# One 64-column accumulation per group in place of two 32-column ones in the second pass of a graph layer

### Which function is being tuned?

```python
total = jnp.concatenate([atom_src, atom_dst, nbr_fea], axis=1)
total = batch_norm(total @ W_full + b_full, bn1_g, bn1_b)
filter_fea, core_fea = jnp.split(total, 2, axis=1)
nbr_msg = jax.nn.sigmoid(filter_fea) * jax.nn.softplus(core_fea)
atom_update = jax.ops.segment_sum(nbr_msg, edge_dst, num_segments=N)
```

### What does the change do?

Both halves of a group now use the base of its first half. The one-hots are 64 columns wide instead of 32; a group's eight matmuls form one accumulation of 64 columns instead of two of 32 columns with four matmuls each; VectorE makes one addition of 64 columns per group, so two per pair instead of four, each with one base address read instead of two.

```diff
-            ps_s = [psum(f"ps_s{q}", [F + 1, 2, WINH], st) for q in range(4)]
+            ps_s = [psum(f"ps_s{q}", [F + 1, WIN], st) for q in range(4)]
-            hot2 = sb("hot2", [P, 2, 2, SLOTS, WINH], fp32, st)
+            hot2 = sb("hot2", [P, 2, 2, SLOTS, WIN], fp32, st)
...
-                                                iota_w[:, 0:WINH].unsqueeze(1).to_broadcast([P, nu * SLOTS, WINH]),
-                                                rel_all[:, ds(2 * k, nu), :, :].rearrange("p u h s -> p (u h s)").unsqueeze(2).to_broadcast([P, nu * SLOTS, WINH]),
+                                                iota_w[:, :].unsqueeze(1).to_broadcast([P, nu * SLOTS, WIN]),
+                                                rel_all[:, ds(2 * k, nu), :, :].rearrange("p u h s -> p (u h s)").unsqueeze(2).to_broadcast([P, nu * SLOTS, WIN]),
...
-                            firsts = [v.value_load(base_i[0:1, ds(4 * k + 2 * u + h, 1)], min_val=0, max_val=N - 1) for h in range(2)]
-                            for h, first in enumerate(firsts):
-                                q = 4 * k + 2 * u + h
-                                if h == 0:
-                                    v.wait_ge(summed, 2 * k + u + 1)
-                                if late(q, 1):
-                                    v.wait_ge(added, q)
-                                window = agg[0:F + 1, ds(first, WINH)]
-                                nc.vector.tensor_tensor(window, window, ps_s[2 * (r % 2) + u][:, h, :], ALU.add).then_inc(added, 1)
+                            first = v.value_load(base_i[0:1, ds(4 * k + 2 * u, 1)], min_val=0, max_val=N - 1)
+                            v.wait_ge(summed, 2 * k + u + 1)
+                            if late(2 * k + u, 1):
+                                v.wait_ge(added, 2 * k + u)
+                            window = agg[0:F + 1, ds(first, WIN)]
+                            nc.vector.tensor_tensor(window, window, ps_s[2 * (r % 2) + u][:, :], ALU.add).then_inc(added, 1)
...
-                                                    base_bc[:, :, :].unsqueeze(3).to_broadcast([P, NG, 2, 4]), ALU.subtract).then_inc(rels, 1)
+                                                    base_bc[:, :, 0:1].unsqueeze(3).to_broadcast([P, NG, 2, 4]), ALU.subtract).then_inc(rels, 1)
...
-                                pe.wait_ge(added, 4 * k + 2 * u - 6)
+                                pe.wait_ge(added, 2 * k + u - 3)
                             for s in range(SLOTS):
-                                done = nc.tensor.matmul(ps_s[2 * b + u][:, s // 4, :], msg[:, 2 * b + u, s, :], hot2[:, b, u, s, :],
-                                                        start=(s % 4 == 0), stop=(s % 4 == 3))
+                                done = nc.tensor.matmul(ps_s[2 * b + u][:, :], msg[:, 2 * b + u, s, :], hot2[:, b, u, s, :],
+                                                        start=(s == 0), stop=(s == SLOTS - 1))
```

More of the change, by code:

```diff
@@ L801, in build_gnn @@
             ps_m = [psum(f"ps_m{q}", [P, 4, P], st) for q in range(4)]
-            ps_s = [psum(f"ps_s{q}", [F + 1, 2, WINH], st) for q in range(4)]
+            ps_s = [psum(f"ps_s{q}", [F + 1, WIN], st) for q in range(4)]
             rel_all = sb("rel_all", [P, NG, 2, 4], fp32, st)
-            hot2 = sb("hot2", [P, 2, 2, SLOTS, WINH], fp32, st)
-            sums = WindowSums("b", st, agg, F + 1, ps_s[0][:, :, :].rearrange("p h w -> p (h w)"))
+            hot2 = sb("hot2", [P, 2, 2, SLOTS, WIN], fp32, st)
+            sums = WindowSums("b", st, agg, F + 1, ps_s[0][:, :])
             sig_r, soft_r, msg_t_r = sem("sig_r"), sem("soft_r"), sem("msg_t_r")
```

### Where does the old version spend its time?

How to read it: one execution, slowest core, us unless ns; L and a number is a source line. 1 busy time by engine, 2 the same in 40 slices (tenths; PEclk the granted TensorE clock), 3 DMA queues, 4 the chain that set the end, 5 groups by cost and what they waited for, 6 DMA issues and landing times. The chain is left out here.

```text
span 1634.1 us, 28235 instructions
## 1 busy us (share of the span) xinstructions
PE 1386.0 (85%) x5915; PEld 736.2 (45%) x5915; DVE 1071.0 (66%) x3311; ACT 669.7 (41%) x944; POOL 954.4 (58%) x877
## 2 busy tenths in 40 slices
PE   1389999999999999999999999996289989930799
PEld 1333333333333333333333333332089989920566
DVE  7166766776676777777667766774366566548883
ACT  0133433443343344443333434442486576113462
POOL 5377777777777777777777777773065635310000
PEclk9999999999998999999999999997575575555888
DMA  1355554555554555555545544552665574011000
GB/s 53 84 126 124 134 125 124 132 131 132 128 131 108 132 132 132 131 132 132 131 125 132 132 125 125 125 131 70 271 240 199 200 245 164 1 42 40 1 10 11
DMA packets 246300, 197.88 MB, mean 121 GB/s; under 512 B 185520, under 2 KB 193367, under 8 KB 239847
## 3 DMA queue, kind: packets, MB, share of 16 engines
q1 hardware_dynamic: 191303, 117.74, 25.6%
q10 hardware_dynamic: 29088, 52.97, 10.6%
q0 software_dynamic: 25856, 26.53, 7.8%
HBM read 140.14 MB, written 56.99 MB: 121 GB/s over the span
## 5 line engine op out<-in xcount | busy, mean ns | idle before, releaser
L436 POOL DMA_INDIRECT Z<-h_tab,idx x808 | 800.9, 991 | 274.5 <-issue 257.6
L582 PE MATMUL ps_tot<-hot_t,B_win 64*128 64x512 f32 x404 | 388.1, 1092 | 0.0
L470 DVE TENSOR_SCALAR hot_key<-iota_key,key 128x800 bf16<-128x800 int16 x808 | 357.5, 442 | 0.0
L619 PE MATMUL ps_cnt<-hot_key,hot_lo 128*128 128x416 bf16 (+1 forms) x1616 | 337.8, 370 | 0.0
L619 PEld LDWEIGHTS ps_cnt<-hot_key,hot_lo 128*128 128x128 bf16 x1616 | 164.9, 107 | 305.5 <-issue 222.2
L542 ACT ACTIVATE ZT<-ps_z 128x512 f32<-128x512 f32 x202 | 110.1, 594 | 374.7 <-PE ps_z L589 339.5
L594 PE MATMUL ps_tot<-ZT,w_edge 128*128 128x512 f32 x404 | 204.7, 630 | 39.3 <-ACT ZT L542 38.5
L469 DVE TENSOR_SCALAR hot_lo<-iota_lo,lo_f 128x128 bf16<-128x128 int16 x808 | 221.6, 274 | 2.2
L497 DVE BATCH_NORM_STATS2 stats<-tot 128x512 f32 (+1 forms) x200 | 138.6, 693 | 128.0 <-ACT tot L557 124.7
L557 ACT ACTIVATE tot<-ps_tot 128x512 f32<-128x512 f32 x202 | 120.7, 597 | 234.1 <-PE ps_tot L582 234.1
L549 ACT ACTIVATE count<-ps_cnt 128x416 f32 (+1 forms) x404 | 183.7, 509 | 79.1 <-DVE ps_cnt L482 58.2
(11 more groups left out here) (166 smaller groups left out, 994.3 us busy)
## 6 DMA issues: line engine op xcount, KB each, us to landing
total_d<-tot ACTq DMA_DIRECT2D x202, 256.0 KB
ring<-total_d SPq DMA_DIRECT2D x50, 1024.0 KB, 5.1
Z<-in_edge_attr SPq DMA_DIRECT2D x201, 128.0 KB
d_row<-in_dst SPq DMA_DIRECT2D x100, 256.0 KB
Z<-h_tab,idx POOLq DMA_INDIRECT x808
B_win<-b_tab SPq DMA_DIRECT2D x101, 32.0 KB
idx<-in_src SPq DMA_DIRECT2D x100, 4.0 KB
dst_at<-in_dst SPq DMA_DIRECT2D x100, 4.0 KB
```

The source lines that it names most:

```text
L436: pool.indirect_dma_start(Z[:, u, s, 0:F], None, h_tab[:, :], bass.IndirectOffsetOnAxis(ap=idx[:, u, s:s + 1], axis=0)).then_inc(gathered[ ...
L470: done = nc.vector.tensor_scalar(hot_key[:, h, s, :], iota_key[:, :], key[:, u, 1, 4 * h + s:4 * h + s + 1], None, ALU.is_equal)
L582: return nc.tensor.matmul(ps_tot[h][:, :], B_win[:, place, :], edges, start=False, stop=stop)
L619: last = nc.tensor.matmul(ps_cnt[h][k][:, :, :], hot_lo[:, h, s, :], hot_key[:, h, s, a0 * WINH:b0 * WINH], start=(s == 0), stop=(s == 3))
```

### What were the times without the change?

| | before |
|---|---|
| median time | 1638.12 us |
| the profiled execution, its time and its span | 1635.95 us, 1634.1 us |
| TensorE matmul, busy | 1386.0 us (85%) |
| TensorE weight load, busy | 736.2 us (45%) |
| VectorE, busy | 1071.0 us (66%) |
| ScalarE, busy | 669.7 us (41%) |
| GpSimd, busy | 954.4 us (58%) |

### What was predicted before the run?

TensorE at 1.2 GHz bounds the second pass at 5.2 us a pair; at the upper clock VectorE and the feed do at about 4.1, 0.8 less over 50 pairs: 40 us less, 1598 us, range 1572 to 1645.

### Did it help?

Change in run time: -4.6%.

The changed kernel takes 1562.85 us (median of 4 runs, 1558.68 to 1566.29) against 1636.73 us for the kernel before, run beside it. The ratio is 0.9535, with a 95% interval of 0.9484 to 0.9585: about 74 us less. In two experiments the executions of one kernel lay up to 4% apart, and their ratios go by the fastest of them alone, which each place states.

A forecast was written before the change was run, and what follows sets the result against it.

The forecast's parts named there:

- The weight load is the limit of a sum record, and 64 streamed columns nearly hide under it: TensorE's sum matmuls, second pass: weight load takes about 115 ns a record at 1.2 GHz; doubling the stream adds almost nothing.
- The denser stream brings the upper clock in most of the pass: TensorE, second pass: upper clock level expected in most of it; the larger term, 40 us less.
- The gap between the additions is two address reads, so halving them saves 0.6 us: VectorE, before a pair's second addition: gap of 1.28 and 1.26 us read as address reads, about 0.6 us less.
- The one-hot grows by 0.5 us, the additions shrink by 0.6: VectorE, per pair: one-hot from 0.68 to about 1.2 us; two additions from 0.51 to about 0.22 us, twice a pair.
- VectorE and the feed hold a pair at 4.1 us: Second pass at the upper clock: VectorE and the feed limit it at about 4.1 us a pair, 0.8 less.
- The strongest way that I gave to the other side: TensorE: stream and load don't overlap at 1.2 GHz, 1.7 us more a pair, about 1705 us; chance of slower 0.15.

### Why the prediction got the direction and not the size

I forecast 1598 us, 40 us less, in a range down to 1572; it became 1562.85, about 74 us less. **The main cause is TensorE's clock, and behind it VectorE's shorter round.** In the second pass the granted clock rose from 0.59 to 0.98, which lifted TensorE's limit of 5.2 us a pair; VectorE then set the pace, at 3.44 us a step instead of 4.92. Neither alone is worth the whole. The wider stream alone raised the clock to 0.92 and took 1619.26 us beside 1648.53 before, a ratio of 0.9833. VectorE's round shortened alone, by moving its address reads ahead while 32 columns were streamed, took 1648.87 beside 1648.2, and the clock was 0.58 even in its shortest execution. The changed kernel cut back to 32 streamed columns, with all that the change saves on VectorE, took 1651.07 beside 1648.53 (ten executions from 1600.48 to 1659.06; the three fastest give 0.9802). The whole change: 0.9535.

**The weight load is the limit of a sum record, and 64 streamed columns nearly hide under it: right.** At 2.4 GHz 32 records took 2.08 us with 64 columns and 2.05 with 32. At 1.2 GHz 2 us held 21 records with either width. The runs show that the stream's width is not the limit; that the weight load is was not tested by itself.

**The denser stream brings the upper clock in most of the pass: right.** With 64 streamed columns the second pass ran at 0.92 and 0.98, with 32 at 0.50 to 0.59, under VectorE's old program as under the new one. It did not prevent every drop: with only the stream widened the clock was 0.50 from 1198.5 to 1200.5 us, after a gap of 2.67 us in TensorE's work, and 1.00 again from 1202 us, while in the kernel before, after a gap of 2.15 us, it was 0.50 from 1230 to 1310 us. How busy TensorE's records look did not tell it: with the changed kernel cut back to 32 streamed columns, TensorE was busy 262.44 of 265 us in the profiled execution, at 0.50; with only the stream widened it was busy 163.75 of 228 us, at 0.92. The Trainium skill, "TensorE: Matmul & The Clock Gate", section "What's actually happening", says that a monitor sets the clock by how busy the array has been. Where busy is read as the busy share of the records, these two windows go the other way, and the measurement decides: records without a gap did not hold the upper level here.

**The gap between the additions is two address reads, so halving them saves 0.6 us: the first half held, the second is the step that failed, and the largest part of the miss.** The gap fell from 1.27 to 0.21 us, 1.06 instead of 0.6. What removed it was not the smaller number of reads: the changed kernel with all reads put back took 1561.66 us, a ratio of 0.9459 to the kernel before, with the same gap of 0.21 us. It was their place in VectorE's program. In the kernel before, the second addition of a group waits for the first, and the next group's reads stand behind it; they start when VectorE has nothing else to do. The changed kernel has one addition per group, so its reads stand ahead of that wait and can run under the copies. Moving both reads of a group behind it brought the gap to 1.43 us and the time to 1630.02 us; moving all four of a pair ahead, in the kernel with only the stream widened, brought the gap from 1.26 to 0.20 and the time from 1619.26 to 1598.21.

**The one-hot grows by 0.5 us, the additions shrink by 0.6: right.** Between 1190 and 1360 us the one-hot's mean went from 1277 to 1783 ns. Two additions of together 0.51 us became one of 0.20 to 0.22, twice a pair.

**VectorE and the feed hold a pair at 4.1 us: wrong, 3.44.** The difference, 0.66 us over 51 steps, is 34 us, the whole miss. 0.46 us of it is the gap above (1.06 less 0.6). The other 0.2 us lies in the value that the sum started from: 4.1 us after a saving of 0.7 means a round of 4.8 us before, for which the prediction gives no row, and the run with only the stream widened, which kept VectorE's old program, took 4.56 us a step. The feed did not set the pace: loads, ScalarE and GpSimd kept up with 3.31 us a pair (322 GB/s and GpSimd busy 18.0 of 20 us from 1270 to 1290).

Of the way from before to after, the stream accounts for 251.0 to 232.5 us of the pass, and the place of the reads, on top of it, for 212.4. The last step, to 175.2, was not taken apart by a run: four additions become two, and the one-hot grows, so that it can cover the 0.78 us that four reads had left open ahead of the first addition. Fewer reads are not what it took, as the changed kernel with all reads put back was no slower. The strongest way that I gave to the other side, stream and load in sequence at the low clock, did not occur: the records came as close together with 64 columns as with 32.

### What carries over to other kernels?

Look at the granted clock where an engine seems saturated: a TensorE whose records leave no gap may be at half its clock, as it was here, and a wider stream that adds nothing to the time of a record can then make it faster while it computes more. When one engine's limit falls, the next engine's round is the price, so work it out from the same trace before forecasting. Put reads of an address into a register ahead of every wait for an instruction in flight, and only as many as the work before them can cover.

### What did the runs show that I had not expected?

One read of an address into a register takes VectorE's program an estimated 0.6 to 0.7 us: two behind a wait left gaps of 1.26 and 1.43 us, and with a pair's four reads ahead of its first addition, in the kernel with only the stream widened, the one-hot, the copies and an uncovered 0.78 us together took 2.67 us (1300.54 to 1303.21 us in that run's timeline). Whether four reads show depends on the work that covers them: in that run a one-hot and the copies were 0.68 and 1.28 us, while in the changed kernel with all reads put back they were 1.64 and 1.28 us, and four reads a pair cost nothing that can be measured.

In the changed kernel, VectorE's one-hots and GpSimd's products are longer where they overlap. After GpSimd's last product, which ends at 1355.72 us, the one-hot takes 1.22 us; just before, beside it, 1.63:

```profile
1352.96 1.63 DVE L882 TENSOR_TENSOR hot<-iota_w,rel_all 128x1024 f32<-128x1024 f32 x1
1353.47 2.25 POOL L976 TENSOR_TENSOR ring<-ring 128x512 f32<-128x512 f32 x1
...
1356.26 1.22 DVE L882 TENSOR_TENSOR hot<-iota_w,rel_all 128x1024 f32<-128x1024 f32 x1
```

GpSimd's product of a pair went from a mean of 2512 ns to 3150 ns:

```profile
L976 POOL TENSOR_TENSOR ring<-ring 128x1024 f32<-128x1024 f32 (+1 forms) x51 | 159.0, 3150 | 27.6 <-ACT ring L939 24.0
```

The Trainium skill, "SBUF — State Buffer", section "SBUF: two separate sides", says that VectorE, in an operation with two inputs in SBUF, and GpSimd take one pair of ports by an exclusive lock, so that the later one waits. Both readings agree with that in direction; no run here took the contention away by itself.
